# Attention heads in pairs: values of two heads (both later attentions) and scores of two heads (attention 2) issued in turn on different strips of TensorE's array

### What does this kernel compute?

```python
# attention 2 (L1_attn): 8 heads of 24 features, and 2 groups of 96
attn = softmax(einsum('bhnd,bhmd->bhnm', q, k) * scale)
origin = einsum('bhnm,bhmd->bhnd', attn, v)            # all 8 heads
for i, w in enumerate([w_g0, w_g1]):                   # the groups, one after the other
    cur = xg[:, :, i] + head_x
    q2, k2, v2 = split(cur @ w.T)
    head_x = softmax(q2 @ k2.T * scale) @ v2
    outputs.append(head_x + origin[:, :, i])
out = concat(outputs) @ w_proj.T + b_proj
...
# the last stage (L1_ffn): router bits, 12 heads of 16 features, an MLP of 768, low-rank tail
s = softmax(einsum('bhqd,bhkd->bhqk', q, k) / sqrt(16))
o = einsum('bhqk,bhkd->bhqd', s, v)
h = x + bits[:, :, 0:1] * (o @ wo.T + bo)
ff = gelu(ln(h) @ fc1_w.T + fc1_b) @ fc2_w.T + fc2_b
out = h + bits[:, :, 1:2] * ff ; out = out + up(down(out)) chosen by bits
```

### What was edited?

It touches only TensorE's order and the ring `pT` (three in place of two).

- **Last stage.** `values` takes two heads, n and n + 1, image by image in turn: head n of image 0, head n + 1 of image 0, head n of image 1, and so on. It is called at even places from 2 on for heads n - 2 and n - 1, and after the last place for heads 10 and 11. It waits for the copy of the second head before it starts.
- **Attention 2, values.** Heads 0 and 1 go together at place 3 and heads 2 and 3 at place 5, head 4 alone at 6, head 5 alone at 8, heads 6 and 7 together after the last place. Groups alone, as before.
- **Attention 2, scores.** Units 3 and 4 go together at place 1, units 8 and 9 at place 6, units 1 and 2 of the next step at place 9; the others alone. A pair waits for both banks first.

In `attn1_phase` (attention 2):

```diff
-        p, pT, mx = sb("p", [N, SLOTS, G, N]), sb("pT", [N, 2, G, N]), sb("mx", [N, 2, G])
+        p, pT, mx = sb("p", [N, SLOTS, G, N]), sb("pT", [N, 3, G, N]), sb("mx", [N, 2, G])
...
-            def scores(it, n):
+            def ready(it, n):
                 u = UNITS[n]
-                o_ = units.bank(n)
                 if u == "g0":
                     pe.wait_ge(*proj.copied(it, GK0))
...
                 pe.wait_ge(*units.free(it, n))
+
+            def score(n, j):
+                u = UNITS[n]
+                c = slice(j * N, (j + 1) * N)
+                if u in ("g0", "g1"):
+                    return mm(units.bank(n)[0:N, c], gq[:, c], gk[:, c], start=True, stop=True)
+                t, r = u // 4, 32 * (u % 4)
+                return mm(units.bank(n)[0:N, c], q[r:r + HD, t, c], k[r:r + HD, t, c], start=True, stop=True, tile_position=(r, 0))
+
+            def scores(it, *ns):
+                for n in ns:
+                    ready(it, n)
                 for j in range(G):
-                    c = slice(j * N, (j + 1) * N)
...
-                m.then_inc(units.filled.sem, 1)
+                    for n in ns:
+                        m = score(n, j)
+                        if j == G - 1:
+                            m.then_inc(units.filled.sem, 1)
...
-            def values(it, n):
-
+            def group_values(it, n):
...
+            def values(it, *ns):
+                for n in ns:
+                    pe.wait_ge(*done(pt_out, it, n))
+                    if UNITS[n] == 0:
+                        pe.wait_ge(*proj.copied(it, V0))
+                        pe.wait_ge(*proj.copied(it, V1))
+                    if UNITS[n] % HQ == 0:
+
+                        pe.wait_ge(*done(o_ok, it, UNITS[n] // HQ - 1))
+                for j in range(G):
+                    for n in ns:
+                        u = UNITS[n]
+                        r = 32 * (u % HQ)
+                        m = mm(O[r:r + 32, j * N:(j + 1) * N], v[:, j, u, :], pT[:, n % 3, j, :], start=True, stop=True,
+                               tile_position=(0, r))
+                        if j == G - 1:
+                            m.then_inc(pv_ps.sem, 1)
...
                 for n in range(NU):
-                    if n + AHEAD < NU or not last:
-                        scores(*unit(it, n + AHEAD))
+                    if n == 0 and first:
+                        scores(it, 2)
+                    if n in (1, 6):
+                        scores(it, n + 2, n + 3)
+                    if n in (3, 4, 5):
+                        scores(it, n + 2)
+                    if n == 8 and not last:
+                        scores(it + 1, 0)
+                    if n == 9 and not last:
+                        scores(it + 1, 1, 2)
...
-                    if n > 0:
+                    if n in (1, 7):
+                        group_values(it, n - 1)
+                    if n in (3, 5):
+                        values(it, n - 2, n - 1)
+                    if n in (6, 8):
                         values(it, n - 1)
-                values(it, NU - 1)
+                values(it, NU - 2, NU - 1)
```

In `ffn1_phase` (the last stage; the ring `pT` grows there too):

```diff
             def values(it, n):
 
-                pe.wait_ge(*done(pt_out, it, n))
+                pe.wait_ge(*done(pt_out, it, n + 1))
...
-                r = 32 * (n % HQ)
                 for j in range(G):
-                    m = mm(O[r:r + 32, j * N:(j + 1) * N], v[:, j, n, :], pT[:, n % 2, j, :], start=True, stop=True,
-                           tile_position=(0, r))
-                m.then_inc(pv_ps.sem, 1)
+                    for h in (n, n + 1):
+                        r = 32 * (h % HQ)
+                        m = mm(O[r:r + 32, j * N:(j + 1) * N], v[:, j, h, :], pT[:, h % 3, j, :], start=True, stop=True,
+                               tile_position=(0, r))
+                        if j == G - 1:
+                            m.then_inc(pv_ps.sem, 1)
...
-                    if n > 0:
-                        values(it, n - 1)
-                values(it, NU - 1)
+                    if n > 0 and n % 2 == 0:
+                        values(it, n - 2)
+                values(it, NU - 2)
...
-                    cp(pT[:, n % 2, :, :], PT[0:N, 0:GN], ACT.Copy).then_inc(pt_out.sem, 1)
+                    cp(pT[:, n % 3, :, :], PT[0:N, 0:GN], ACT.Copy).then_inc(pt_out.sem, 1)
```

More of the change, by code:

```diff
@@ L1386, in scores @@
                 pe.wait_ge(*units.free(it, n))
-                for j in range(G):
-                    c = slice(j * N, (j + 1) * N)
[L1389 to L1393, removed]
-                m.then_inc(units.filled.sem, 1)
+            def score(n, j):
[8 more added lines that the diff above has]
+                    ready(it, n)
+                for j in range(G):
+                    for n in ns:
+                        m = score(n, j)
+                        if j == G - 1:
+                            m.then_inc(units.filled.sem, 1)
             def turn(it, n):
@@ L1405, in turn @@
                 m.then_inc(pt_ps.sem, 1)
-            def values(it, n):
+            def group_values(it, n):
                 u = UNITS[n]
                 pe.wait_ge(*done(pt_out, it, n))
[L1411 to L1425, removed]
-                for j in range(G):
-                    m = mm(O[r:r + 32, j * N:(j + 1) * N], v[:, j, u, :], pT[:, n % 2, j, :], start=True, stop=True,
-                           tile_position=(0, r))
-                m.then_inc(pv_ps.sem, 1)
@@ new lines, in group_values @@
+                tile = HX0 if u == "g0" else HX1
+                pe.wait_ge(*(proj.copied(it, GV0) if u == "g0" else group.copied(it, GV1)))
+                pe.wait_ge(*group.free(it, tile))
+                for j in range(G):
+                    m = mm(group.bank(tile)[0:GD, j * N:(j + 1) * N], gv[:, j, :], pT[:, n % 3, j, :], start=True, stop=True)
+                m.then_inc(group.filled.sem, 1)
+            def values(it, *ns):
[14 more added lines that the diff above has]
+                            m.then_inc(pv_ps.sem, 1)
@@ L1787, in ffn1_phase @@
         q, qh, k, v = sb("q", [TF, 2, GN]), sb("qh", [TF, HEADS, GN]), sb("k", [TF, 2, GN]), S.f_v
-        p, pT, mx = sb("p", [N, AHEAD + 1, G, N]), sb("pT", [N, 2, G, N]), sb("mx", [N, 2, G])
+        p, pT, mx = sb("p", [N, AHEAD + 1, G, N]), sb("pT", [N, 3, G, N]), sb("mx", [N, 2, G])
         ot, den, o = sb("ot", [128, 2, GN]), sb("den", [N, G, HQ]), sb("o", [N, G, D])
```

### Where does the old version spend its time?

One profiled execution on the slowest core, in us unless ns is written; L12 is line 12 of the kernel. 1 busy time (PEld: TensorE's weight loads), 2 busy tenths in 40 slices (PEclk: granted clock), 3 DMA queues, 4 the chain that ended last, 5 costly groups with the idle time before them and its releaser, 6 DMA issues. The chain is left out here.

```text
span 1162.3 us, 14603 instructions
## 1 busy us (share of the span) xinstructions
PE 935.0 (80%) x4708; PEld 666.9 (57%) x4708; DVE 480.5 (41%) x1200; ACT 316.1 (27%) x587; POOL 398.4 (34%) x258
## 2 busy tenths in 40 slices
PE   5189794235779999959979599798999999999793
PEld 3056574124457777737767478536675775767351
DVE  0144655212544444636465447206371371442200
ACT  0012221111223333313323133224443243342100
POOL 2001587777820087722838400021211211200000
PEclk9569855567879999977788889559989989999767
DMA  5290012323333244430111100000000000000000
GB/s 157 72 289 17 11 33 45 68 50 79 80 96 103 83 104 116 110 120 10 32 21 29 24 1 1 1 0 1 1 1 1 2 11 0 2 11 1 13 0 13
DMA packets 83824, 52.54 MB, mean 45 GB/s; under 512 B 43890, under 2 KB 79083, under 8 KB 82797
## 3 DMA queue, kind: packets, MB, share of 16 engines
q1 hardware_dynamic: 41679, 38.02, 11.1%
q0 software_dynamic: 40960, 11.98, 5.9%
q10 hardware_dynamic: 1120, 1.70, 0.5%
HBM read 28.67 MB, written 21.69 MB: 43 GB/s over the span
## 5 line engine op out<-in xcount | busy, mean ns | idle before, releaser
L306 POOL DMA_INDIRECT work<-ys_scratch,place x64 | 152.9, 2389 | 104.6 <-issue 104.6
L295 POOL DMA_INDIRECT xs_scratch<-e_t,e_routed x64 | 152.3, 2380 | 37.8 <-issue 28.1
L1181 DVE TENSOR_SCALAR ex_bb<-ex_up 128x384 f32<-128x384 f32 x44 | 24.5, 557 | 162.5 <-PE ex_up L1092 98.5
L1091 PE MATMUL ex_up<-e_wa,ex_x 128*128 x176 | 76.7, 518 | 9.6 <-issue 7.9
L1092 PE MATMUL ex_up<-e_wb,e_ex_x 65*128 x176 | 74.2, 503 | 0.0
L2252 POOL TENSOR_SCALAR f_qh<-f_q,c4a 96x452 f32<-96x452 f32 x24 | 33.6, 1412 | 117.9 <-ACT f_q L2103 117.9
L1074 PE MATMUL ex_xt<-ident,ex_xb 128*128 128x128 f32 x88 | 23.5, 291 | 52.9 <-DMA ex_xb<-xs_scratch 30.0
L2362 DVE TENSOR_REDUCE f_mx<-f_ps 113x4 f32<-113x452 f32 x48 | 30.0, 624 | 72.0 <-PE f_ps L1936 71.9
L1936 PE MATMUL f_ps<-f_k,f_qh 96*113 96x113 f32 x384 | 51.3, 278 | 0.7 <-DVE f_p L2366 0.7
L1149 ACT ACTIVATE ex_sg<-ex_up 128x384 f32<-128x384 f32 x44 | 21.6, 492 | 108.7 <-PE ex_up L1092 106.6
L2179 ACT ACTIVATE f_pT<-f_ps 113x452 f32<-113x452 f32 x48 | 26.2, 546 | 91.7 <-PE f_ps L1943 91.7
(11 more groups left out here) (355 smaller groups left out, 2067.3 us busy)
## 6 DMA issues: line engine op xcount, KB each, us to landing
ex_xb<-xs_scratch SPq DMA_DIRECT2D x88, 96.0 KB
ys_scratch<-ex_yb SPq DMA_DIRECT2D x88, 96.0 KB
xs_scratch<-e_zeros SPq DMA_DIRECT2D x62, 96.0 KB
e_wa<-in_wa SPq DMA_DIRECT2D x4, 1152.0 KB
e_wb<-in_wb SPq DMA_DIRECT2D x4, 576.0 KB
patches<-in_patches SPq DMA_DIRECT2D x6, 288.0 KB, 6.3
out<-H SPq DMA_DIRECT2D x4, 339.0 KB
xs_scratch<-e_t,e_routed POOLq DMA_INDIRECT x64
```

Source lines behind the costliest of these rows:

```text
L295: nc.gpsimd.indirect_dma_start(out=dram.xs, out_offset=bass.IndirectOffsetOnAxis(ap=S.pos[:, j, k:k + 1], axis=0), in_=S.t[:, j, :], in_of ...
L306: nc.gpsimd.indirect_dma_start(out=S.yk[:, it % 2, j, k, :], out_offset=None, in_=dram.ys[it // X.steps], in_offset=bass.IndirectOffsetOnA ...
L1091: mm(o, x1[:, p % 3, t], S.wa[:, bass.ds(w, 2 * I)], start=True, stop=False)
```

### How long did it take before?

| | us |
|---|---|
| three executions | 1175.92, 1164.63, 1151.81 |
| median | 1164.63 |
| the profiled execution | 1164.33 |
| its span, first to last instruction | 1162.3 |
| mean granted clock of TensorE | 0.821 of full |

### Did it help?

Change in run time: -1.1%.

The changed kernel takes 1148.65 us (median of 20 runs, 1138.11 to 1157.05) against 1161.30 (20 runs, 1151.81 to 1175.92): 12.7 us less, a ratio of 0.9888 with a 95% interval of 0.9857 to 0.9920. Six further runs beside other kernels gave 1140.26 against 1155.64, ratio 0.9857 (0.9776 to 0.9938). A ratio here leaves out the executions that are over 1.5% above the fastest of the same kernel, so it is not quite the ratio of the two medians. The profiled executions are 19.8 us apart: span 1142.5 against 1162.3, 1144.53 against 1164.33 as timed.

The account below looks back on a forecast made before the run. TensorE was taken to bound the last stage, gathers attention 2 until 670 us. Savings of 14.7 us (last stage) and 4.1 (attention 2) made 18.8, from 1164.33 to 1145.5; likeliest range 1139 to 1151, wider range 1130 to 1159.

Parts of the forecast that it names:

- likeliest case: Whole kernel: the forecast of 1145.5 us, range 1139 to 1151, chance 0.52.
- Price of a pair: Last stage: values of two heads in turn take 1.00 us, bounds 0.90 and 1.68; gain 0.89 per pair.
- old x16: Last stage: values of a step's two last heads, already one behind the other before the change, 1.32 us.
- a rival: "Everything counts": VectorE's chain is looser and pairs keep the clock up; 1129 to 1139 us, chance 0.20.
- `late_y` waits for VectorE: Last stage: `late_y` moves by 0.59 us, not 1.88; 1.3 lost in each of steps 1 and 2, 1.0 in step 3.
- Waits for `f_o`: Last stage: TensorE's waits for divided outputs ahead of values, 3.5 us in five, go as pairs come one head later.
- Middle step 82.5 in place of 86.0: Last stage: expected length in us of a middle step in the changed profile, against the one before.
- Attention 2, locked to the gathers until 670 us: Attention 2, steps 0 to 2: GpSimd's gathers set the pace, so what TensorE saves before 670 us is waited away.
- the term of 4.1: Attention 2 behind 670 us: 1.0 us saved in the rest of step 2 and 3.1 in step 3.
- Clock against it: Rival: longer waits, as ahead of `late_y`, add half-clock stretches of 6.8 us costing 3.4 each; 1151 to 1160, chance 0.20.
- No overlap of values: Rival: pairs of values take 1.68 us in place of 1.00, giving back 16.3; 1162 us, chance 0.04.
- Slower: Rival: narrow strips keep half clock for 31 us in each last-stage step; 1193 us, chance 0.04.

Follow-up runs that it names:

- the last stage alone: Last stage as changed, attention 2 as in the kernel before: 1139.90 us against 1158.85 for the kernel before, ratio 0.9822 (0.9773 to 0.9871).
- attention 2 alone: Attention 2 as changed, last stage as in the kernel before: 1162.41 us against 1158.85 for the kernel before, ratio 1.0020 (0.9966 to 1.0075).
- The exchange on VectorE: Changed kernel with VectorE's norm for `f_y` ahead of the next step's statistics in the last stage: 1146.95 us, ratio 0.9897 to the kernel before.
- the lead-in filled: Changed kernel plus 13 unread identity matmuls in four waits ahead of the last stage's first step: 1134.79 us, ratio 0.9808 to the kernel before.
- not in turn: Changed kernel, pairs in place, but one head's four images issued before the other's, in both stages: 1143.16 us, ratio 0.9863 to the kernel before.
- four heads: Changed kernel with last-stage values of four heads in turn on four strips, five `pT` buffers: 1139.80 us, ratio 0.9815 to the kernel before.

### Why was the prediction right, and where it was off?

The time forecast was 1145.5, 18.8 us less; measured were 12.7 less, 1148.65, inside the likeliest case's own range. The direction and where the gain comes from were right: the last stage alone gives it, attention 2 alone nothing. That the size came as near is in part luck, as the points show:

- **Price of a pair**, 1.00 with bounds of 0.90 and 1.68: 0.90, the lower bound. The slot for the offset and the strip does not exist. I had no term for the old x16 becoming cheaper too (1.31 to 0.90) except in a rival. Together 0.9 per step too little. Its row on overlap was misread, too: the earlier trace rows counts the instructions that run in the window, ten, and not those that start; eight start there, against four on one strip, and a lone strip has seven in a window of that length (851.05 to 851.45). That the strips overlap stands.
- **`late_y` waits for VectorE**, 1.3 lost in steps 1 and 2: 1.6 (2.35 and 2.34 to 3.98 and 3.99); step 3 1.0: 1.0 (0.52 to 1.54). VectorE's hole ahead of that softmax did not close: it went from 0.59 to 0.23, set now by VectorE's own chain, so `late_y` came forward by 0.36 and not by 0.59. The exchange on VectorE shows that its statistics are what stands ahead.

```profile
841.24 0.63 DVE L2388 TENSOR_REDUCE f_mx<-f_ps 113x4 f32<-113x452 f32 x1 [0.23 <-DVE f_hh L2439]
```

- **Waits for `f_o`** ahead of values gone: yes.
- **Middle step 82.5 in place of 86.0**, 3.5 less: 5.1 less in the first traces. The term that was mis-sized is the price of a pair, with the old x16: 0.9 of it per step. Over two traces of each kernel the two middle steps are 3.6 and 5.4 less, 4.5 on average, near 3.5 + 0.9 less the 0.3 more that `late_y` lost; the rest of the 5.1 lies within what two traces of one kernel differ by.
- **Attention 2, locked to the gathers until 670 us**: shown by the second and third statistics of the steps, 60.5 to 61.1 us apart in every trace. But the term of 4.1 does not show. Of step 0 I wrote that what TensorE saves is waited away; in fact the new wait of `scores` (3,4) made the lock's entry 1.2 late, and a cost in front of a lock is not waited away. Alone these pairs measured 1.0020 (0.9966 to 1.0075), so 4.1 us less is just outside; the 1.2 explains a part of what is missing, and the rest stays open. In the trace of the profile step 3 of attention 2 gained 8 us, which I might have taken as proof; the same kernel's second trace has nearly nothing of it, at a clock of 0.78 in place of 0.87 (`e_z` at 751.53, 238.2 behind the first statistics at 513.37; 238.7 before).
- **Clock against it** had 0.20 and was partly right, though not by its mechanism. Over all runs the mean clock fell from 0.822 to 0.803: twice the missing share of the span is half clock, about 412 us before and 453 after. I put it to longer waits ahead of `late_y`. Shortening those by 1.6 us each gave no higher clock (0.802 over six runs), and filling most of two longer waits (`a_hx`) changed nothing in the last stage. With the lead-in filled half clock ended 2.9 and 2.6 us behind `e_z`, in both traces, against 11.5 at the least in the other twelve. What TensorE saved (about 6 us of busy time in each middle step) was more than I counted, what came of it in the median less, so the sum was near for two errors of opposite sign: that is luck.
- **No overlap of values** fell: 0.90 and not 1.68. With it fell, for column strips, the rule of the Trainium skill quoted there (TensorE: Matmul & The Clock Gate, Part 3). Another page of the Trainium skill, TensorEngine Tiling (Array Packing), Tiling Modes, says that different tiles load weights and multiply in parallel, column tiles of 128 rows by 32 among them; the 0.90 and 0.92 us for two and four heads agree with that one.
- **Slower** did not come.

What stays open: whether the pairs themselves lower the granted clock, or only end up in more unlucky stretches. Over its runs the kernel not in turn had 0.822, like before, the changed one 0.803 to 0.808, attention 2 alone 0.811, the last stage alone 0.814, four heads 0.800. And what decides the fork at `e_z` when the lead-in is not filled.

### What carries over to other kernels?

Small matmuls that use one strip each can go two at a time (here on column and on row strips) or four (here on column strips) for the price of one, if they stand in the queue together and take turns. In the middle steps here, by one trace of each kernel, taking turns was the last third of the gain; the times do not show it. Ask of every saved microsecond whether a lock (here a gather) comes next, and of every new wait whether it stands in front of one. Where TensorE's clock changes within a program, compare stretches of equal clock before you believe a difference of whole traces, and take two traces of one kernel before you explain one.

### What did the runs show of the hardware?

- 32 matmul instructions on four column strips take 0.92 us, 16 on two 0.90, 8 on one 0.90, up to the start of the next group.
- Issued head by head, 16 take 1.31 us: the second strip's matmuls start before the last ones of the first strip that were issued ahead of them (in the trace before, its first starts at 919.815, the first strip's last at 920.105).
- The same program has two courses at one place, 12 us apart (first step 91.8 and 103.8): half clock until 11.5 or until 44.6 us behind the same instruction.
- With thirteen matmuls nobody reads (26 instructions) ahead of the stage that TensorE bounds, half clock ended 2.9 and 2.6 us behind `e_z` in two traces; the ratio was 0.9808 against 0.9888 and 0.9857, which is not told apart from both. Thirty-two (64 instructions) in each of two longer waits, about 145 and 85 us ahead of `e_z`, left the last stage as it was.
- A stretch of TensorE at half clock may hold through dense work: 44.56 us with TensorE busy 40.71 of them.
